# First graph attention: three of ten masked products on GpSimd, a score row in PSUM, five score rows

### What does this kernel compute?

```python
def gat_layer(x, W, a_src, a_dst, bias, src, dst, heads, out_c, concat):
    n = x.shape[0]
    h = (x @ W).reshape(n, heads, out_c)
    al_s = jnp.einsum('nhc,hc->nh', h, a_src)
    al_d = jnp.einsum('nhc,hc->nh', h, a_dst)
    e = jax.nn.leaky_relu(al_s[src] + al_d[dst], NEG_SLOPE)
    m = jax.ops.segment_max(e, dst, num_segments=n)
    ex = jnp.exp(e - m[dst])
    z = jax.ops.segment_sum(ex, dst, num_segments=n)
    alpha = ex / (z[dst] + 1e-16)
    msg = h[src] * alpha[:, :, None]
    out = jax.ops.segment_sum(msg, dst, num_segments=n)
...
h = gat_layer(x, W1, a_src1, a_dst1, b1, src, dst, heads=8, out_c=96, concat=True)
```

### Which lines change?

In this layer, steps 2, 5 and 8 of every ten are masked by GpSimd, which multiplies by a float32 copy of the counts that it makes during the first head. In those steps ScalarE bounds the score with a Relu ahead of its exponential. ScalarE copies the first of the head's two score rows to PSUM (three banks) once in each head, and VectorE reads it there. The ring of score tiles has five places, and the output keeps four banks of PSUM, for two heads.

```diff
+                    if first:
+                        nc.vector.tensor_scalar(rows["room"], al[:, :, 0:heads], -0.2, 1.0, ALU.mult, ALU.add).then_inc(rows["scol_done"], 1)
...
-def leaky_scores(nc, rows, h, s, dst):
+def leaky_scores(nc, rows, h, s, dst, row=None):
-    nc.vector.scalar_tensor_tensor(dst, rows["ab"][:, h % 2, 0, :], rows["scol"][:, 0, s, h:h + 1], rows["ab"][:, h % 2, 1, :],
+    row = rows["ab"][:, h % 2, 0, :] if row is None else row
+    nc.vector.scalar_tensor_tensor(dst, row, rows["scol"][:, 0, s, h:h + 1], rows["ab"][:, h % 2, 1, :],
                                    ALU.add, ALU.max).then_inc(rows["l_done"], 1)
...
-    PR, GO = P.shape[1], 5
+    PR, GO = len(P), 5
+    RING, ON_POOL = 4, (2, 5, 8)
...
+        counts = rows["srow"]
+        row = ps[:NT, RING:RING + 3, :].rearrange("p b n -> p (b n)")[:, 0:N]
...
-            return (2 * h + t // GO) % BANKS, t % GO * (C + 1)
+            return (2 * h + t // GO) % RING, t % GO * (C + 1)
...
+        @block.gpsimd
+        def _(pool):
+            for i, (h, s) in enumerate(steps):
+                if on_pool(i):
+                    if h == 0:
+                        nc.gpsimd.tensor_copy(counts[:, ON_POOL.index(s), :], CT[:, s, :]).then_inc(counts_done, 1)
+                        pool.wait_ge(counts_done, ON_POOL.index(s) + 1)
+                    pool.wait_ge(x_done, i + 1)
+                    nc.gpsimd.tensor_tensor(P[i % PR], P[i % PR], counts[:, ON_POOL.index(s), :], ALU.mult).then_inc(p_done_pool, 1)
...
-                if s == 0 and h >= 4:
-                    pe.wait_ge(o_out, T * (h - 3))
-                pe.wait_ge(p_done, i + 1)
+                if s == 0 and h >= RING // 2:
+                    pe.wait_ge(o_out, T * (h - RING // 2 + 1))
+                masked_by(pe, i)
...
+            def copy_row(h):
+
+                act.wait_ge(rows["ab_ld"][h % 2], LANDED * (h // 2 + 1))
+                if h:
+                    act.wait_ge(l_done, T * h)
+                nc.scalar.activation(row, rows["ab"][:, h % 2, 0, :], ACT.Copy).then_inc(row_in, 1)
+
+            copy_row(0)
             for i, (h, s) in enumerate(steps):
+                if s == T - 1 and h + 1 < heads:
+                    copy_row(h + 1)
                 act.wait_ge(l_done, i + 1)
-                exponentials(nc, rows, h, s, P[:, i % PR, :], x_done)
+                if on_pool(i):
+                    nc.scalar.activation(P[i % PR], P[i % PR], ACT.Relu, scale=-1.0, bias=rows["room"][:, s, h:h + 1]).then_inc(room_done, 1)
+                    act.wait_ge(room_done, pool_steps(i + 1))
+                    nc.scalar.activation(P[i % PR], P[i % PR], ACT.Exp, scale=-1.0, bias=rows["one"]).then_inc(x_done, 1)
+                else:
+                    exponentials(nc, rows, h, s, P[i % PR], x_done)
...
                 if s == 0:
                     dve.wait_ge(rows["ab_ld"][h % 2], LANDED * (h // 2 + 1))
+                    dve.wait_ge(row_in, h + 1)
                 if i >= PR:
                     dve.wait_ge(w_done, i - PR + 1)
-                leaky_scores(nc, rows, h, s, P[:, i % PR, :])
+                leaky_scores(nc, rows, h, s, P[i % PR], row)
...
-                dve.wait_ge(x_done, i + 1)
-                masked_scores(nc, P[:, i % PR, :], CT[:, s, :], p_done)
+                if not on_pool(i):
+                    dve.wait_ge(x_done, i + 1)
+                    masked_scores(nc, P[i % PR], CT[:, s, :], p_done)
...
-                P = g["room"][:NT, 0:3 * N].rearrange("p (r n) -> p r n", r=3)
+                P = [g["room"][:NT, r * N:(r + 1) * N] for r in range(4)] + [rows["spare"][:]]
```

More of the change, by code:

```diff
@@ L1278, in gat_rows @@
     slots = min(heads, SRING)
-    rows = {"srow": sb("srow", [NT, slots, N]), "ab": sb("ab", [NT, 2, 2, N]), "junk": sb("junk", [NT, N], BF16),
+    rows = {"srow": sb("srow", [NT, slots, N]), "ab": sb("ab", [NT, 2, 2, N]), "spare": sb("spare", [NT, N if heads > 1 else N // 2]),
             "mx": sb("mx", [NT, heads, T]), "cols": sb("cols", [NT, heads, 4, T]), "scol": sb("scol", [NT, 2, T, heads])}
     rows.update({n: new_sem(nc, c, name + n) for n in ("mx_done", "sv", "cols_done", "scol_done", "ab_st", "l_done", "x_done", "p_done")})
+    rows["junk"] = rows["spare"][:, 0:N // 2].bitcast(BF16)
     rows["s_ld"] = [new_sem(nc, c, name + f"s_ld{i}") for i in range(slots)]
@@ L1540, in gat_attention @@
         rz = sb("rz", [NT, 2, T])
-        v, w_done, o_done, rz_done, o_out = (
-            sem("v"), sem("w_done"), sem("o_done"), sem("rz_done"), sem("o_out"))
+        v, w_done, o_done, rz_done, o_out, row_in, p_done_pool, room_done, counts_done = (
+            sem("v"), sem("w_done"), sem("o_done"), sem("rz_done"), sem("o_out"), sem("row_in"), sem("p_done_pool"), sem("room_done"), sem("counts_done"))
+        counts = rows["srow"]
         l_done, x_done, p_done = rows["l_done"], rows["x_done"], rows["p_done"]
+        row = ps[:NT, RING:RING + 3, :].rearrange("p b n -> p (b n)")[:, 0:N]
         block = c.enter_context(nc.Block(no_gpsimd_drain=True))
@@ L1547, in place, with on_pool, pool_steps, masked_by @@
         def place(h, t):
-            return (2 * h + t // GO) % BANKS, t % GO * (C + 1)
+            return (2 * h + t // GO) % RING, t % GO * (C + 1)
+        def on_pool(i):
+            return steps[i][1] in ON_POOL
+        def pool_steps(i):
+            return len([j for j in range(i) if on_pool(j)])
+        def masked_by(eng, i):
+            if on_pool(i):
+                eng.wait_ge(p_done_pool, pool_steps(i + 1))
+            else:
+                eng.wait_ge(p_done, i + 1 - pool_steps(i + 1))
         @block.sync
@@ L1558, in _ @@
             for i, (h, s) in enumerate(steps):
-                if s == 0 and h >= 4:
-                    pe.wait_ge(o_out, T * (h - 3))
-                pe.wait_ge(p_done, i + 1)
+                if s == 0 and h >= RING // 2:
+                    pe.wait_ge(o_out, T * (h - RING // 2 + 1))
+                masked_by(pe, i)
                 for t in range(T):
                     bank, at = place(h, t)
-                    last = nc.tensor.matmul(ps[:NT, bank, at:at + C + 1], P[:, i % PR, t * NT:(t + 1) * NT], hx[:, s, h, :],
+                    last = nc.tensor.matmul(ps[:NT, bank, at:at + C + 1], P[i % PR][:, t * NT:(t + 1) * NT], hx[:, s, h, :],
                                             start=(s == 0 and t % GO == 0), stop=(s == T - 1), skip_group_check=True)
@@ L1572, in _ @@
         def _(act):
-            act.wait_ge(rows["scol_done"], 2)
+            act.wait_ge(rows["scol_done"], 3)
             def scale(h, t):
@@ L1613, in reciprocals @@
                 nc.vector.reciprocal(r, r).then_inc(rz_done, 1)
-            dve.wait_ge(rows["scol_done"], 2)
+            dve.wait_ge(rows["scol_done"], 3)
             leaky(0)
@@ L2406, in program @@
         stat = c.enter_context(nc.sbuf_tensor("stat", [NT, T, 4], F32))
-        eps = c.enter_context(nc.sbuf_tensor("eps", [128, 3], F32))
+        eps = c.enter_context(nc.sbuf_tensor("eps", [128, 4], F32))
         ps = c.enter_context(nc.psum_tensor("ps", [128, BANKS, 512], F32))
@@ L2460, in constants @@
                             nc.gpsimd.memset(eps[:, 2:3], BIG)
+                            nc.gpsimd.memset(eps[:, 3:4], 1.0)
                             nc.gpsimd.memset(low["RT"][:], 1.0)
@@ L2494, in program @@
                 rows = gat_rows(nc, s, "g1_", 8)
-                rows["big"] = eps[:NT, 2:3]
+                rows["big"], rows["one"] = eps[:NT, 2:3], eps[:NT, 3:4]
+                rows["room"] = s.enter_context(nc.sbuf_tensor("g1_room", [NT, T, 8], F32))[:]
                 gat_project(nc, "h1_", g["w"], (g["w_in"], 32), g["wa1"], XT, hx, al, 8, MN, CT, ident, ps, True, rows, ald, abd)
-                P = g["room"][:NT, 0:3 * N].rearrange("p (r n) -> p r n", r=3)
+                P = [g["room"][:NT, r * N:(r + 1) * N] for r in range(4)] + [rows["spare"][:]]
                 gat_attention(nc, "g1_", hx, 8, CT, ps, rows, abd, P, O1)
```

### What did one profiled run look like?

One profiled execution on the slowest core, in us unless ns is written; L12 is line 12 of the kernel. 1 busy time (PEld: TensorE's weight loads), 2 busy tenths in 40 slices (PEclk: granted clock), 3 DMA queues, 4 the chain that ended last, 5 costly groups with the idle time before them and its releaser, 6 DMA issues. The chain is left out here.

```text
span 1666.2 us, 24758 instructions
## 1 busy us (share of the span) xinstructions
PE 1423.7 (85%) x8462; PEld 1103.5 (66%) x8463; DVE 1016.5 (61%) x1866; ACT 554.9 (33%) x1276; POOL 199.8 (12%) x324
## 2 busy tenths in 40 slices
PE   4889898999496479718888869999969999999997
PEld 3577776865243245418777755555548998999997
DVE  7688887257511559989999965513244563364264
ACT  4588881003410351014555541310022222232232
POOL 0122220400110000000000005000013412111200
PEclk8899998999799669959999989999989999999999
DMA  6000001133599615001312010100012001000011
GB/s 158 1 0 0 0 0 57 48 110 119 179 368 392 192 48 106 30 1 31 61 31 61 1 67 16 30 1 0 0 41 66 11 20 39 20 20 16 23 47 47
DMA packets 78374, 102.47 MB, mean 62 GB/s; under 512 B 33898, under 2 KB 58599, under 8 KB 77167
## 3 DMA queue, kind: packets, MB, share of 16 engines
q1 hardware_dynamic: 76242, 93.14, 18.6%
q0 software_dynamic: 1280, 6.29, 1.0%
q10 hardware_dynamic: 770, 1.92, 0.4%
HBM read 90.33 MB, written 11.01 MB: 61 GB/s over the span
## 5 line engine op out<-in xcount | busy, mean ns | idle before, releaser
L1564 PE MATMUL ps<-B,gat_room 125*125 125x97 f32 x1600 | 199.2, 282 | 76.2 <-DVE gat_room L1524 76.2
L1564 PEld LDWEIGHTS ps<-B,gat_room 125*125 125x125 f32 x1600 | 186.7, 194 | 89.1 <-DVE gat_room L1524 86.6
L554 PE MATMUL ps<-gat_room,expert_w 125*128 125x250 bf16 x1600 | 182.4, 272 | 21.8 <-ACT expert_w L588 21.8
L554 PEld LDWEIGHTS ps<-gat_room,expert_w 125*128 125x128 bf16 x1600 | 152.9, 98 | 46.0 <-ACT expert_w L588 29.7
L1317 DVE CUSTOM_DVE_ANT_0 g_junk<-g_srow,MN 125x1250 bf16<-125x1250 f32 x90 | 137.9, 1532 | 22.3 <-DMA g_srow<-ald 15.4
L1519 ACT ACTIVATE gat_room<-gat_room,g_scol 125x1250 f32<-125x1250 f32 x80 | 106.9, 1338 | 106.2 <-DVE gat_room L1513 106.2
L588 ACT ACTIVATE expert_w<-expert_w,g_act_edges 125x128 bf16<-125x128 bf16 x400 | 127.7, 390 | 41.0 <-DVE expert_w L513 41.0
L1513 DVE SCALAR_TENSOR_TENSOR gat_room<-g_ab,g_scol 125x1250 f32<-125x1250 f32 x80 | 120.8, 1511 | 5.0 <-PE ps L1564 4.4
L1524 DVE SCALAR_TENSOR_TENSOR gat_room<-gat_room,CT 125x1250 f32<-125x1250 f32 x80 | 116.4, 1455 | 1.4 <-ACT gat_room L1519 1.3
L1506 PE MATMUL ps<-gat_room,A 128*125 128x384 f32 x240 | 80.3, 499 | 0.0
L1506 PE MATMUL ps<-gat_room,B 128*125 128x384 f32 x240 | 79.4, 494 | 0.0
(11 more groups left out here) (366 smaller groups left out, 2840.3 us busy)
## 6 DMA issues: line engine op xcount, KB each, us to landing
expert_w<-in_L_ffn_wi_dram SPq DMA_DIRECT2D x10, 1152.0 KB, 9.9
g_ab<-abd SPq DMA_DIRECT2D x9, 1093.8 KB
arena<-in_L_ffn_wo_dram SPq DMA_DIRECT2D x8, 1152.0 KB, 13.1
gat_room<-in_L_ffn_wi_dram SPq DMA_DIRECT2D x6, 1152.0 KB, 13.2
expert_w<-in_L_ffn_wo_dram SPq DMA_DIRECT2D x6, 1152.0 KB, 13.9
g_srow<-ald SPq DMA_DIRECT2D x9, 546.9 KB
A<-in_L_gnn_W_dram SPq DMA_DIRECT2D x12, 384.0 KB, 5.5
gat_room<-in_L_gnn_W_dram SPq DMA_DIRECT2D x4, 1152.0 KB, 12.2
```

The lines of the kernel that those rows point to most:

```text
L554: last = nc.tensor.matmul(sums[:, off:off + T * WIN], A[:, h, i, g, :], G[:, h, g, :], start=False, stop=True, skip_group_check=True)
L1564: last = nc.tensor.matmul(ps[:NT, bank, at:at + C + 1], P[:, i % PR, t * NT:(t + 1) * NT], hx[:, s, h, :], start=(s == 0 and t % GO == 0), ...
```

### How fast was the old version?

| what | us |
|---|---|
| median of 3 runs | 1666.27 |
| the profiled execution | 1667.39 |
| its span | 1666.2 |
| first matmul of the attention's 80 steps starts | 742.0 |
| last matmul record of it starts | 972.1 |
| busy in 794 to 823: VectorE / TensorE / ScalarE / GpSimd | 28.97 / 24.49 / 16.31 / 0.00 of 29.00 |
| granted TensorE clock in 742 to 765 / 794 to 823 | 0.71 / 1.00 |

### What did the forecast say?

VectorE was taken to bound the stage at 28 us a head; 28 - 4.2 + 3 + 2.2 = 29, +8 us in all, +1.4 first copy, about 4.4 off for five tiles: net +5. Predicted 1668 us, range 1648 to 1682.

### What happened to the run time?

New time over old: 0.9962, so close to no change.

The kernel after takes 1658.59 us at the median of 6 runs (1656.74 to 1661.56), against 1665.68 us (6 runs) for the kernel before: a ratio of 0.9962, 95% interval 0.9944 to 0.998. That is 7.1 us less, a small gain, and clear of noise. I had forecast 1668.

What follows compares the result with a forecast made beforehand.

Steps and rivals of the forecast that it cites:

- The sign: Whole kernel: net +5 us, sign trusted little; chances 0.33 faster, 0.41 within 0.5%, 0.26 slower.
- The sum itself: Whole kernel: +8 us over the heads, +1.4 for the first row copy, about 4.4 off for five tiles; net +5.
- 3 us a head: VectorE's masks behind GpSimd's products: each loses about 1.5 us, in two of three such steps.
- 2.2 us a head: Head's end: VectorE waits about 2.2 us while ScalarE does Relu, exponential, two scalings and the row's copy.
- the 4.2 removed: VectorE in each head: three masks of ten go to GpSimd, 3 x 1.4 = 4.2 us, 34 us over 8 heads.
- the 1.4 of the first copy: First copy of the score row by ScalarE: adds 1.4 us to the kernel.
- The mask behind GpSimd's product: VectorE's next mask after a GpSimd product, with one leaky tile to make meanwhile: loses about 1.5 us.
- The 2.9: GpSimd's product: estimated 2.9 us long, scaled to 1250 elements, holding VectorE off for 2.4 us.
- VectorE bounded the stage: The stage: VectorE bounds it at 28 us a head, about 1.4 us each for leaky scores and mask.
- the 4.4 us for the five tiles: Ring of score tiles: five tiles remove about 4.4 us that VectorE waited for TensorE.
- the other side named in the forecast: Stage: mask does not wait for GpSimd, only row's copy is lost; about 2 us a head less, about 1646 us.
- Taking turns: GpSimd and VectorE operations with two SBUF inputs alternate; leaky scores with one PSUM input run beside GpSimd, masks do not.

### Why was the prediction wrong?

The forecast was 1668 us, no change with a slight rise; measured were 7.1 us less (1658.6 against 1665.7). The sign was wrong. The sum itself came to +5, so 1671; the 1668 written down was 3 us lower, and no term says why. The time lies in the range (1648 to 1682) because that was wide: the sum was 12 us off.

**The main cause of the gain.** More than half comes from the ring of five score tiles: put alone into the kernel before, it gave 1661.6 us against 1665.8, 4.1 us less, because VectorE no longer waits at the start for TensorE to be done with one of three tiles (4.4 us in the trace before, none after). In the traces the stage fell by 4.9 us with the ring alone and by 7.5 with the whole change. GpSimd took three masks a head from VectorE, but a head fell only from 28.36 to 27.90 us. Nearly all was given back as new waits: 1.9 us a head in two masks that wait for GpSimd's product, and 1.6 us at the head's end. Whether the products on GpSimd would gain anything with three score tiles was not tested.

**The step that failed** is the pair of sizes "3 us a head" and "2.2 us a head". I expected 5.2 us a head to come back, more than the 4.2 removed, so that a head would last 29 us and eight heads 8 us more; 3.5 came back in these two places, against 3.9 removed (28.36 less 27.90, and the 3.5), and beside the ring the stage fell by 2.6 us. These 10.6 us (8 and 2.6) and the 1.4 of the first copy are the 12 us of the sum's error. Both mechanisms were there.

- *The mask behind GpSimd's product, put at 1.5 us, costs 0.86 to 1.0 us.* The forecast does not say how the 1.5 comes about; a product of 2.9 us, less the one leaky score of 1.4 us that VectorE has to make meanwhile, gives it. The 2.9 was scaled from 1.81 us for 768 elements to 1250. Measured, one mask came 1.4 us after the start of a product that lasts 2.40 us, the other 1.7 us after the start of one that lasts 2.84. With the product cut to one column, the masks fell back from 2.45 and 2.31 us to 1.45 and the kernel took 1642.6 us, so this wait is worth 16 us in all (1.9 us a head makes 15).
- *The wait at the head's end, put at 2.2 us, costs 1.6 us,* and it is met seven times and not eight. How the 2.2 was reached the forecast does not say. Its pieces on ScalarE (Relu, exponential, two scalings, copy) come to 4.6 us at 1.34 us for each large one and 0.56 for both scalings; they ran in 4.3, since each starts a little before the end of the one ahead and the copy lasts 1.21, and VectorE had a mask and a leaky score to make beside them. Where VectorE has one more mask to do over the copy, the wait goes: with the products moved to steps 1, 4 and 7, no wait for the copy was left, though that mask then lost 1.1 us to a product.
- *The first copy of the row, put at 1.4 us, is free in the trace.* It is ScalarE's first work of the stage, and a load of the engine's function table, which before came behind the first leaky score, now runs while that score is made. The timeline of the kernel before, and then that of the kernel after:

```profile
735.53 0.16 DVE L1331 SCALAR_TENSOR_TENSOR g_cols<-al,g_cols 125x10 f32<-125x10 f32 x1
...
737.78 1.28 ACT L1519 ACT_TABLE_LOAD   x1 [40.13 <-DVE gat_room L1513]
...
740.45 1.46 DVE L1524 SCALAR_TENSOR_TENSOR gat_room<-gat_room,CT 125x1250 f32<-125x1250 f32 x1 [1.32 <-ACT gat_room L1519]
```

```profile
734.03 0.16 DVE L1332 SCALAR_TENSOR_TENSOR g_cols<-al,g_cols 125x10 f32<-125x10 f32 x1
...
735.85 1.28 ACT L1523 ACT_TABLE_LOAD   x1
...
738.91 1.46 DVE L1528 SCALAR_TENSOR_TENSOR gat_room<-gat_room,CT 125x1250 f32<-125x1250 f32 x1
```

From the last small operation to the first mask it is 4.9 us in both.

**What held.** VectorE bounded the stage, and the 4.4 us for the five tiles came, as 4.1. The masks did wait for GpSimd (2.45 and 2.31 us), against the other side named in the forecast, 1646 us. Taking turns was read rightly out of another stage of the kernel before, and the runs bear it out from both sides: with the row read from SBUF again, so that the leaky scores too take turns, the kernel took 1690.3 us, and a leaky score behind a product lasted 4.10 us in place of 1.51. The Trainium skill, "SBUF — State Buffer", section "Who interferes with whom", says that a VectorE instruction with two SBUF inputs contends with a GpSimd one that reads SBUF, that whichever issues first has the shared ports for its whole length, and that one with at most one SBUF input, outside its two-port modes, does not contend; the traces agree (1.51 us beside GpSimd with a PSUM input, 4.10 with two SBUF inputs).

**What I had not seen** is how much the waits depend on the order of the work, and not on the sharing alone. With the leaky scores made two steps ahead of the mask, nothing else changed, VectorE had two leaky scores (2.9 us) to make while a product ran, the mask behind them took its 1.45 us, a head fell to 24.8 us, and the kernel took 1635.8 us, 1.9% less than before. Making the row's copy ahead of two scalings took the head to 24.3 us, a gain that the whole time does not show clear of noise. And who starts first decides: two steps ahead with products in steps 0, 3 and 6, one began 0.24 us ahead of a mask in every head, that mask took 3.92 us and the kernel 1665.1; with 0.4 us of small work moved behind the mask it started first, took 1.45 us, and the kernel took 1639.7.

### What carries over to other kernels?

When work goes to GpSimd beside VectorE, count which VectorE operations read two tiles from SBUF, keep one input in PSUM where it can be (31.7 us here), and order the work so that an operation that takes turns starts just ahead of GpSimd's and not behind it, with enough of the other kind to make while GpSimd runs: here that was worth 23 us (1658.6 to 1635.8), three times what the whole change brought. Price a hand-over by simulating two or three steps of the order by hand with the durations of the trace, and count every wait that it makes; when the sum comes out near nothing, its sign is not known. Look for such waits in the duration of an operation against its undisturbed one, since they do not show as idle time.

### What was not expected of the hardware?

GpSimd's product of 1250 float32 numbers a partition took 2.40 us in some steps and 2.82 to 2.86 us in others. In the kernel after it was the longer time in step 2 of every head, on the third of the five tiles. With the third and fourth tile changed for each other, the longer time moved from step 2 to step 8. It is not a property of one tile, though: with products in steps 0, 3 and 6, those on the first and the fourth tile took the longer time too. The first product of one such run, on the first tile, which started ahead of any mask:

```profile
743.31 2.83 POOL L1586 TENSOR_TENSOR gat_room<-gat_room,g_srow 125x1250 f32<-125x1250 f32 x1 [5.89 <-ACT gat_room L1630]
```

What fits every undisturbed product of these runs on the first four tiles, which lie side by side, is the pair that is multiplied: with the tile's number (its place in SBUF) and the number of its copy of the counts both counted from one, the product is slow where the two differ by 0 or 2 and takes 2.40 us where they differ by 1 or 3. No run was made to test this, and why it should matter stays open.

The granted clock of TensorE fell in some heads of the kernel after, to 0.94 and then 0.88, and came back to 1.00; in all heads after the first of the order two steps ahead, with steps 2, 5 and 8 on GpSimd, it was 1.00. The windows of the kernel after (length; PE, PEld, DVE, ACT, POOL busy; granted clock; DMA share; GB/s):

```profile
854.92:882.82 27.90, 24.40 (x201) 23.77 (x202) 26.26 (x21) 20.31 (x25) 7.64 (x3) 0.94 0.23 46
882.82:910.71 27.89, 25.71 (x201) 25.26 (x202) 26.25 (x20) 20.30 (x25) 7.64 (x3) 0.88 0.17 46
910.71:938.62 27.91, 23.01 (x201) 22.21 (x202) 26.26 (x21) 20.32 (x25) 7.64 (x3) 1.00 0.00 1
```

The head lasts 27.9 us at each of them, so the clock cost nothing there: TensorE is not what bounds it. Where the slack is smaller it did cost: with the leaky scores two steps ahead and products in steps 0, 3 and 6, two heads at 0.88 lasted 28.6 and 29.4 us in place of 27.0; VectorE waited for TensorE 1.6 us in the first and 0.4 in the second, where one more mask also came behind a product. In the second window above, the clock was 0.50, the lower of TensorE's two levels, for some 6 us behind a stop of TensorE of 1.87 us, and 1.00 otherwise; heads that stayed at 1.00 have a stop as long, and what made it fall was not tested.
